# One core, a recurrence of 256 steps: W13's products directly behind W2's, and the b2 product in the slot of the idle product

## The chip, the cores and the metric

One core of one Trainium2 chip runs the whole program. The metric is device time in microseconds (us); a kernel's time is the median of its runs.

## The reference

Three layers follow one another on an input of 8 images of 16x16 tokens with 128 channels. Only the second and the third matter here.

```python
# layer 1: self-attention inside each image, residual         -> t (8, 256, 128)
# layer 2: a recurrence over the 256 tokens, 8 rows at a time, on h = layernorm(t)
def step(carry, ht):
    H_prev, H_prev_tilde = carry                               # the last 5 of each
    temp = jnp.tanh(H_prev @ W1 + (ht @ W2)[:, None, :] + H_prev_tilde @ W3)
    w_t = jax.nn.softmax(temp @ v, axis=1)
    ht_hat = jnp.sum(H_prev_tilde * w_t, axis=1)
    ht_tilde = ht + jax.nn.relu(ht_hat)
    ...                                                        # shift both windows by one
# t = t + ys
# layer 3: mixture of 8 experts on n = layernorm(t), top 2 by softmax(n @ Wr.T + br)
h = jax.nn.gelu(jnp.einsum('nd,edh->enh', xf, W1) + b1[:, None, :], approximate=False)
o = jnp.einsum('enh,ehd->end', h, W2) + b2[:, None, :]
y = jnp.einsum('ne,end->nd', comb, o)
# t = t + y
```

Each step of the recurrence needs the result of the step before, so the 256 steps cannot run side by side. The experts' work of a token needs only that token's result.

## The kernel before

All engines run code written out by hand: each has its own list of instructions, and semaphores tie the lists together. Nothing is reordered by a scheduler, so what stands first in an engine's code is issued first.

The first layer takes the first sixth of the time and is not touched. Then `over_tiles` walks 16 tiles of 16 steps each (`k` is the tile, `i` the step in it, `n` the step in all), and two more tiles that only finish the experts. While tile `k` of the recurrence runs, the experts of tile `k - 1` (and the last of `k - 2`) are worked off between its steps: one half of an expert (a unit) per step. So TensorE (PE in the profile) has in an ordinary step, in this order:

- two products of `C16` with W3's two halves. `C16` and `R2` are the two parts, high and low, of the step before's attended state. VectorE makes `C16` first, then `CC`, then `R2`;
- three products `Tp` by `nvp`, into the scores;
- two products of `R2` with W3 (they close the sum for the tanh, and release ScalarE's `Tf`, line 466);
- three products `hp` by `w2p`: W2's, which open the next step's sum in the other bank. They need no result of the step;
- the fold, line 731: `GF` by a constant matrix, float32, waits for ScalarE's `GF` (line 527);
- the score product, line 734: `Tf` by `vrep_ws`, float32, waits for `Tf`, and releases ScalarE's `th` (line 501), from which VectorE makes the next `C16`, `CC` and `R2`;
- three products `hp` by `w13p`: W13's, which add to the bank that W2's opened. They need no result of the step either;
- an idle product, line 743, whose result nobody reads: one of 384 columns where the step has a unit, three of 448 where it has none (all of tile 0 and the first seven steps of tile 1). It waits for `t1_ready`, as it writes into free columns of the bank that ScalarE reads for `Tf` and `Tp`;
- the unit: four products `xnT` by `f1p` (up), and the down product of the unit before, line 768, float32;
- `early_work`, in five of the sixteen steps: at `i` = 0, 2 and 11 a float32 transpose (lines 683, 686, 697), at 5 three small products, at 13 the b2 product (line 700), `combT` by `b2s`, float32. It waits for VectorE's copy of `combT` (line 959), which stands in VectorE's step 12, and VectorE adds its result in step 14 (`B2_STEP`).

Every f16 product is made of parts: a helper `product` issues the (high, high), (high, low) and (low, high) parts one behind the other, and all of them carry line 666. A float32 product is two instructions with two weight loads.

Of the kernel before, what the change touches and what calls it, by code (L numbers as in the profile page):

```python
# [53 lines left out]
W5 = WIN * B  # L54
W4 = OLD * B
HCOLS = (S + WIN) * B
B2_STEP = 14
EPS = 1e-5
WS = 64.0
WARM = 384  # L60
ALONE = 448
# [27 lines left out]
def build(nc, x, Wf, bf, Wg, bg, Wh, bh, Wv, bv, gamma, v, W1, W2, W3, Wr, br, F1, b1, F2, b2, consts, out):  # L89
# [4 lines left out]
    with ExitStack() as ctx:  # L94
# [115 lines left out]
        psA = bank[0:2]  # L210
# [5 lines left out]
        def hidden(k, u):  # L216

            return (psA if k >= TILES and u % 2 else [psH] * 2)[0][:, 0:P]
# [57 lines left out]
        def bc(ap, n=WIN):  # L276

            return ap.unsqueeze(1).to_broadcast([P, n, B])

        def in5(ap):  # L280
            return ap.rearrange("p (w b) -> p w b", b=B)
# [7 lines left out]
        def experts_step(k, base, i, last):  # L289


            j, jb = k - 1, base - TS
            j2, jb2 = k - 2, base - 2 * TS
            has, has2 = j >= 0 and not last, j2 >= 0
            unit = expert = None
            if i >= LEAD and has:
                unit = (j % 2, jb, i - LEAD)
            if i < LEAD and has2:
                unit = (j2 % 2, jb2, i - LEAD + UNITS)
            if i >= ACC_LAG and (i - ACC_LAG) % 2 == 0 and has:  # L300
                expert = (j % 2, jb, (i - ACC_LAG) // 2)
            if i < ACC_LAG and (i - ACC_LAG) % 2 == 0 and has2 and (i + TS - ACC_LAG) // 2 < E:
                expert = (j2 % 2, jb2, (i + TS - ACC_LAG) // 2)
            return ((j % 2, jb) if has else None), unit, expert
# [227 lines left out]
        def _(pe):  # L532
# [130 lines left out]
            def product(out, weight, data, start, stop, which=PRODUCTS):  # L663

                for n, (i, j) in enumerate(which):
                    mm = pe.matmul(out, weight[i], data[j], start=(start and n == 0),  # L666
                                   stop=(stop and n == len(which) - 1))
                return mm

            w2w, w3w, w13w, nvw = ([t[:, :] for t in w] for w in (w2p, w3p, w13p, nvp))  # L670

            def h_parts(k, i, steps):

                return [hp[j][:, k * TS + i:k * TS + i + steps, :].rearrange("p t b -> p (t b)") for j in range(2)]
# [3 lines left out]
            warm_in = hp[0][:, 0:ALONE // B, :].rearrange("p t b -> p (t b)")  # L678

            def early_work(i, par, jb):  # L680
                if i == 0:
                    pe.wait_ge(t2_done, jb + TS)
                    pe.transpose(psT[:, 0:P], t2T[:, :, :].rearrange("p b t -> p (b t)"), ident).then_inc(tok_ps, TS)
                if i == 2:
                    pe.wait_ge(xn_done, jb + TS)
                    pe.transpose(psT[:, 0:P], xn[:, :], ident).then_inc(xn_ps, TS)
                if i == 5:

                    pe.wait_ge(xnT_done, jb + TS)
                    pe.wait_ge(xnT2_done, jb + TS)  # L690
                    for n, (i3, j2) in enumerate(PRODUCTS):
                        mm = pe.matmul(psT[:, 0:E], xnT[j2][par][:, :], wrp[i3][:, :], start=(n == 0),
                                       stop=(n == len(PRODUCTS) - 1))
                    mm.then_inc(lg_ps, TS)
                if i == 11:
                    pe.wait_ge(comb_done, jb + TS)
                    pe.transpose(psT[:, 0:P], comb[par][:, :], ident).then_inc(ct_ps, TS)  # L697
                if i == 13:
                    pe.wait_ge(ct_done, jb + TS)
                    pe.matmul(psT[:, 0:P], combT[:, :], b2s[:, :], start=True, stop=True).then_inc(b2_ps, TS)  # L700

            def tile(k, base, steps, chain):
                for i in range(steps):
                    first = k == 0 and i == 0
                    n = base + i
                    p = (i - 1) % 2
                    early, unit, _ = experts_step(k, base, i, k > TILES)
                    q = i % 2
                    if chain and not first:

                        relu = [bc(C16[p][:, :, 1]), bc(R2[p][:, :])]
                        pe.wait_ge(r1_ready, n)
                        product(in5(psA[p][:, 0:W5]), w3w, relu, False, False, FIRST_PART)

                        pe.wait_ge(t2_ready, n)
                        product(psS[p][:, 0:W4], nvw, [Tp[j][1 - p][:, B:W5] for j in range(2)], True, False)

                        pe.wait_ge(r2_ready, n)
                        product(in5(psA[p][:, 0:W5]), w3w, relu, False, True, SECOND_PART).then_inc(projected, 1)
                    if chain:  # L720

                        if first:

                            pe.wait_ge(t1_ready, 1)
                        product(psA[q][:, 0:W5], w2w, h_parts(k, i + 1, WIN), True, False)
                    if chain and not first:

                        pe.wait_ge(f_ready, n)
                        if n == 1:
                            pe.wait_ge(g_ready, 1)  # L730
                        pe.matmul(psS[p][:, 0:W4], fold_w, GF[1 - p][:, :], start=False, stop=False)  # L731

                        pe.wait_ge(tf_ready, n + 1)
                        pe.matmul(psS[p][:, 0:W4], vrep_ws[:, :], Tf[p][:, 0:W4], start=False, stop=True).then_inc(score_ready, 1)  # L734
                    if chain:
                        product(in5(psA[q][:, 0:W5]), w13w, [bc(h) for h in h_parts(k, i, 1)],
                                False, False)

                    if chain and not first:
                        pe.wait_ge(t1_ready, n + 1)  # L740
                        for _ in range(1 if unit else 3):
                            cols = WARM if unit else ALONE
                            pe.matmul(psA[p][:, 64:64 + cols], w2w[0], warm_in[:, 0:cols], start=True, stop=True)  # L743

                    _, before, _ = (experts_step(k, base, i - 1, k > TILES) if i else
                                    experts_step(k - 1, base - TS, TS - 1, k - 1 > TILES))
                    if before and not (k >= TILES and unit):
                        pe.wait_ge(gelu_done, before[1] + before[2] + 1)
                    elif before:

                        pe.wait_ge(gelu_done, before[1] + before[2] + (1 if k == TILES and i == 0 else 0))
                    if unit:
                        jp, jb, u = unit
                        if not before:
                            if k == 1 and u == 0:
                                pe.wait_ge(f1_lo, UNITS)
                            else:
                                pe.wait_ge(gelu_done, jb + u)
                        product(hidden(k, u), [f1p[m][:, u * P:(u + 1) * P] for m in range(2)],
                                [xnT[m][jp][:, :] for m in range(2)], True, True, ALL_PRODUCTS).then_inc(up_ps, 1)  # L760
                    if before:
                        jp, jb, u = before
                        e, half = u // HH, u % HH
                        pe.wait_ge(gelu_done, jb + u + 1)
                        if half == 0 and not (k == 1 and e < 2):

                            pe.wait_ge(acc_done, jb + 2 * (e - 2) + 2)
                        mm = pe.matmul(psO[e % 2][:, 0:D], hid[u % 2][:, :], f2[:, u, :],  # L768
                                       start=(half == 0), stop=(half == HH - 1))
                        if half == HH - 1:  # L770
                            mm.then_inc(down_ps, 2)
                    if early:
                        early_work(i, *early)

            over_tiles(pe, tile)

        @block.vector
# [299 lines left out]
```

## Time and profile before

| | |
|---|---|
| median of 3 runs | 555.17 us (552.11 to 556.45) |
| the profiled execution | 558.15 us |
| its span, first to last instruction | 556.4 us |
| TensorE, busy | 534.8 us (96%) |
| TensorE, weight loads | 446.2 us (80%) |
| VectorE, busy | 420.4 us (76%) |
| ScalarE, busy | 424.4 us (76%) |
| GpSimd, busy | 81.4 us (15%) |
| mean granted TensorE clock | 0.922 |

In the rows, PE is TensorE's matmul, PEld its weight load, DVE VectorE, ACT ScalarE, POOL GpSimd. A row of the timeline gives the start in us from the span's start, how long the group took, the engine, the line, the operation with the tiles that it writes and reads, and how many instructions of one kind are drawn together. The record of a matmul lasts from its issue to its result; matmuls overlap in the array, so the starts, not the lengths, tell how fast TensorE issues them. The kernel's buffers have numbers that the rows leave out.

### The profile page before, as it was taken

The page shows a single profiled execution, that of the slowest core. Times are in us where ns is not written, and L with a number is a line of the kernel's source. Part 1 is how long each engine was busy: PE and PEld are TensorE (multiplying, and loading weights), DVE is VectorE, ACT ScalarE, POOL GpSimd, SP SyncE. Part 2 cuts the span into 40 slices and gives each one's busy share as a digit, 9 for nine tenths or more (in the row PEclk, how much of TensorE's full clock was granted, in tenths as well). Part 3 has the DMA queues.
Part 4 walks back from the last instruction along what each step waited for, and adds up shares of the span by engine and source line. Part 5 has one row for each costly group of instructions (what it writes and reads, how often), then busy time and mean ns, then how long its engine had stood idle before and what let it go on. Part 6 is the DMA issues. An engine that isn't in the chain of part 4 may idle for free. (4 is left out here: it accounts for less than half of the span.)

```text
span 556.4 us, 20404 instructions
## 1 busy us (share of the span) xinstructions
PE 534.8 (96%) x6521; PEld 446.2 (80%) x6521; DVE 420.4 (76%) x2791; ACT 424.4 (76%) x2190; POOL 81.4 (15%) x232
## 2 busy tenths in 40 slices
PE   6999879999999999999999999999999999999986
PEld 4455425668898898999999989999999899989875
DVE  3456565887788888888888888888888888888852
ACT  3225555668888888888888888888888888888853
POOL 2010000011111111111111111111111111111111
PEclk9555555999999999999999999999999999999989
DMA  8100000000000000000000000000000000000000
GB/s 227 28 2 1 0 1 1 4 2 2 3 8 4 8 2 8 2 8 2 8 2 8 3 7 4 8 2 8 2 8 2 9 2 7 4 6 4 6 2 11
DMA packets 7514, 5.89 MB, mean 11 GB/s; under 512 B 1216, under 2 KB 6896, under 8 KB 7408
## 3 DMA queue, kind: packets, MB, share of 16 engines
q1 hardware_dynamic: 6784, 4.57, 3.0%
q8 instruction: 52, 0.85, 0.7%
q14 instruction: 54, 0.44, 0.3%
q10 hardware_dynamic: 528, 0.03, 0.1%
q0 software_dynamic: 96, 0.00, 0.0%
HBM read 3.55 MB, written 1.05 MB: 8 GB/s over the span
## 5 line engine op out<-in xcount | busy, mean ns | idle before, releaser
L970 DVE TENSOR_TENSOR_SCAN CC<-th,DE 128x16 f32<-128x16 f32 x510 | 115.5, 226 | 1.0 <-issue 1.0
L768 PE MATMUL bank<-f,hid 128*128 128x128 f32 x512 | 114.0, 304 | 0.9 <-ACT hid L472 0.6
L527 ACT ACTIVATE GF<-Z,cst 64x32 f32<-64x32 f32 x255 | 105.3, 413 | 7.4 <-ACT Z L508 0.4
L731 PE MATMUL bank<-GF,cst 128*128 128x32 f32 x510 | 104.6, 288 | 0.3
L734 PE MATMUL bank<-Tf,vrep_ws 128*128 128x32 f32 x510 | 104.2, 287 | 0.0
L472 ACT ACTIVATE hid<-bank,b1T 128x128 f32<-128x128 f32 x256 | 95.0, 372 | 7.8 <-PE bank L666 7.0
L666 PE MATMUL bank<-xnT,f1p 128*128 128x128 f16 x1024 | 99.2, 219 | 0.6 <-ACT hid L472 0.6
L743 PE MATMUL bank<-hp,w2p 128*128 128x384 f16 (+1 forms) x299 | 93.4, 337 | 0.0
L731 PEld LDWEIGHTS bank<-GF,cst 128*128 128x128 f32 x510 | 76.7, 190 | 16.9 <-ACT GF L527 0.5
L666 PEld LDWEIGHTS bank<-xnT,f1p 128*128 128x128 f16 x1024 | 78.3, 97 | 10.6 <-ACT hid L472 0.8
L768 PEld LDWEIGHTS bank<-f,hid 128*128 128x128 f32 x512 | 78.1, 193 | 2.4 <-issue 1.8
L734 PEld LDWEIGHTS bank<-Tf,vrep_ws 128*128 128x128 f32 x510 | 76.8, 190 | 2.9
L501 ACT ACTIVATE th<-bank 128x8 f32<-128x8 f32 x255 | 45.6, 179 | 42.7 <-PE bank L734 11.1
L974 DVE SCALAR_TENSOR_TENSOR DE<-CC,yh 128x40 f32<-128x40 f32 x508 | 77.3, 194 | 0.6 <-issue 0.6
L970 DVE TENSOR_TENSOR_SCAN C<-th,DE 128x16 f16<-128x16 f32 x255 | 48.9, 192 | 36.8 <-ACT th L501 30.4
L1009 DVE TENSOR_TENSOR Tp<-Tf,Tp 128x40 f16<-128x40 f32 x255 | 50.6, 198 | 24.9 <-ACT Tp L467 16.6
L466 ACT ACTIVATE Tf<-bank 128x40 f32<-128x40 f32 x256 | 52.2, 204 | 20.8 <-PE bank L666 11.2
L666 PEld LDWEIGHTS bank<-hp,w13p 128*128 128x128 f16 x768 | 61.0, 126 | 0.0
L666 PE MATMUL bank<-hp,w2p 128*128 128x40 f16 x771 | 59.2, 180 | 1.3 <-issue 0.9
L666 PE MATMUL bank<-hp,w13p 128*128 128x40 f16 x768 | 60.0, 181 | 0.0
L666 PE MATMUL bank<-Tp,nvp 128*128 128x32 f16 x765 | 57.8, 176 | 0.0
L508 ACT ACTIVATE Z<-th 64x24 f32<-64x24 f32 x255 | 56.9, 223 | 0.0
(148 smaller groups left out, 994.5 us busy)
## 6 DMA issues: line engine op xcount, KB each, us to landing
x_tok<-in_x_dram SPq DMA_DIRECT2D x4, 256.0 KB, 4.3
f<-in_L_ffn_W_dram SPq DMA_DIRECT2D x1, 1024.0 KB
out_dram<-acc SPq DMA_DIRECT2D x16, 64.0 KB
w<-in_L_attn_W_dram SPq DMA_DIRECT2D x3, 64.0 KB, 4.0
cst<-shape_constants_dram SPq DMA_DIRECT2D x1, 148.5 KB, 2.4
wfg<-in_L_conv_Wf_dram ACTq DMA_DIRECT2D x1, 8.0 KB, 2.6
wfg<-in_L_conv_Wg_dram ACTq DMA_DIRECT2D x1, 8.0 KB, 3.0
bhc<-in_L_conv_bh_dram POOLq DMA_DIRECT2D x1, 0.1 KB, 3.3
```

What stands on the lines that cost most here:

```text
L466: act.activation(Tf[p][:, :], psA[p][:, 0:W5], ACT.Tanh, scale=1 / WS).then_inc(tf_ready, 1)
L472: act.activation(hid[u % 2][:, :], hidden(k, u), ACT.Gelu, bias=b1T[:, u:u + 1], scale=1 / WS).then_inc(gelu_done, 1)
L508: act.activation(Z[p][:, 0:W4 - B], th[p][0:NODES, B:W4, 1], ACT.Abs).then_inc(z_ready, 1)
L527: act.activation(GF[p][0:NODES, :], Z[p][:, :], ACT.Tanh, bias=half_nodes, scale=half_nodes).then_inc(f_ready, 1)
L666: mm = pe.matmul(out, weight[i], data[j], start=(start and n == 0), stop=(stop and n == len(which) - 1))
L731: pe.matmul(psS[p][:, 0:W4], fold_w, GF[1 - p][:, :], start=False, stop=False)
L734: pe.matmul(psS[p][:, 0:W4], vrep_ws[:, :], Tf[p][:, 0:W4], start=False, stop=True).then_inc(score_ready, 1)
L743: pe.matmul(psA[p][:, 64:64 + cols], w2w[0], warm_in[:, 0:cols], start=True, stop=True)
L768: mm = pe.matmul(psO[e % 2][:, 0:D], hid[u % 2][:, :], f2[:, u, :], start=(half == 0), stop=(half == HH - 1))
L970: return dve.tensor_tensor_scan(flat[0], flat[1], flat[2], 0.0, ALU.mult, ALU.add)
L974: return dve.scalar_tensor_tensor(DE[to][:, :, side].rearrange("p (w b) -> p w b", b=B), CC[frm][:, B:W5 + B, 1].rearrange("p (w b) -> p w ...
L1009: dve.tensor_tensor(Tp[1][p][:, :], Tf[p][:, :], Tp[0][p][:, :], ALU.subtract).then_inc(t2_ready, 1)
```

## The change

W13's three products move up, from behind the score product to directly behind W2's three, so they now stand ahead of the fold. At the step `i` = 13 of each tile with a recurrence (`B2_STEP - 1`), the b2 product is issued where the idle product stood, and the idle product of that step is left out; in the tiles without a recurrence it stays where it was.

```diff
                         product(psA[q][:, 0:W5], w2w, h_parts(k, i + 1, WIN), True, False)
+                        product(in5(psA[q][:, 0:W5]), w13w, [bc(h) for h in h_parts(k, i, 1)],
+                                False, False)
...
-                    if chain:
-                        product(in5(psA[q][:, 0:W5]), w13w, [bc(h) for h in h_parts(k, i, 1)],
-                                False, False)
...
                         pe.wait_ge(t1_ready, n + 1)
-                        for _ in range(1 if unit else 3):
-                            cols = WARM if unit else ALONE
-                            pe.matmul(psA[p][:, 64:64 + cols], w2w[0], warm_in[:, 0:cols], start=True, stop=True)
+                        if early and i == B2_STEP - 1:
+                            early_work(i, *early)
+                        else:
+                            for _ in range(1 if unit else 3):
+                                cols = WARM if unit else ALONE
+                                pe.matmul(psA[p][:, 64:64 + cols], w2w[0], warm_in[:, 0:cols], start=True, stop=True)
...
-                    if early:
+                    if early and not (chain and i == B2_STEP - 1):
                         early_work(i, *early)
```

TensorE's list over the step `i` = 13 of a tile, before. The first row closes the sum for the tanh, `hp` by `w2p` at line 666 is W2, `hp` by `w13p` is W13, line 731 the fold, 734 the score product, 743 the idle product, 666 with `f1p` the up products, 768 the down product, 700 the b2 product:

```order
466 L666 MATMUL bank<-R,w3p 128x40 x2
467 L666 MATMUL bank<-hp,w2p 128x40 x3
468 L731 MATMUL bank<-GF,cst 128x32
469 L734 MATMUL bank<-Tf,vrep_ws 128x32
470 L666 MATMUL bank<-hp,w13p 128x40 x3
471 L743 MATMUL bank<-hp,w2p 128x384
472 L666 MATMUL bank<-xnT_1,f1p 128x128 x4
473 L768 MATMUL bank<-f,hid 128x128
474 L700 MATMUL bank<-b2s,combT 128x128
475 L666 MATMUL bank<-C,w3p 128x40 x2
```

The same stretch after the change (lines 733, 736 and 770 are the old 731, 734 and 768):

```order
465 L666 MATMUL bank<-R,w3p 128x40 x2
466 L666 MATMUL bank<-hp,w2p 128x40 x3
467 L666 MATMUL bank<-hp,w13p 128x40 x3
468 L733 MATMUL bank<-GF,cst 128x32
469 L736 MATMUL bank<-Tf,vrep_ws 128x32
470 L700 MATMUL bank<-b2s,combT 128x128
471 L666 MATMUL bank<-xnT_1,f1p 128x128 x4
472 L770 MATMUL bank<-f,hid 128x128
473 L666 MATMUL bank<-C,w3p 128x40 x2
```

W13's row has gone up past the fold and the score product, the b2 row has gone up past the unit, and the idle row is gone. In the other fifteen steps only W13's row moves. The step behind it, as it stands after the change, is such a step:

```order
474 L666 MATMUL bank<-Tp_0,nvp 128x32 x3
475 L666 MATMUL bank<-R,w3p 128x40 x2
476 L666 MATMUL bank<-hp,w2p 128x40 x3
477 L666 MATMUL bank<-hp,w13p 128x40 x3
478 L733 MATMUL bank<-GF,cst 128x32
479 L736 MATMUL bank<-Tf,vrep_ws 128x32
480 L745 MATMUL bank<-hp,w2p 128x384
```

Its idle product, now line 745, stands directly behind the score product. No other engine's list changes.

## Rows read from the trace of the kernel before

**Rows 1.** The page: busy time by engine, and the idle product's group.

```profile
PE 534.8 (96%) x6521; PEld 446.2 (80%) x6521; DVE 420.4 (76%) x2791; ACT 424.4 (76%) x2190; POOL 81.4 (15%) x232
...
L743 PE MATMUL bank<-hp,w2p 128*128 128x384 f16 (+1 forms) x299 | 93.4, 337 | 0.0
```

**Rows 2.** Windows: stretch, length, busy time by engine, granted clock (PEclk).

```profile
core 0: us, PE busy (x) PEld busy (x) DVE busy (x) ACT busy (x) POOL busy (x), PEclk, DMA share, GB/s
88.00:97.40 9.40, 9.40 (x79) 6.73 (x76) 6.29 (x43) 4.91 (x28) 0.00 (x0) 0.50 0.00 0
97.40:537.70 440.30, 436.60 (x6096) 389.26 (x6094) 362.30 (x2582) 373.14 (x2055) 70.09 (x199) 1.00 0.02 5
```

**Rows 3.** Timeline of an ordinary step (tile 6, `i` = 9), all engines.

```profile
271.12 0.17 DVE L1031 SCALAR_TENSOR_TENSOR R<-CC,C 128x8 f16<-128x8 f32 x1
...
271.15 0.41 ACT L527 ACTIVATE GF<-Z,cst 64x32 f32<-64x32 f32 x1
...
271.35 0.22 PE L666 MATMUL bank<-R,w3p 128*128 128x40 f16 x2
271.39 0.15 PEld L666 LDWEIGHTS bank<-hp,w2p 128*128 128x128 f16 x3
...
271.60 0.20 ACT L466 ACTIVATE Tf<-bank 128x40 f32<-128x40 f32 x1
...
271.62 0.30 PEld L731 LDWEIGHTS bank<-GF,cst 128*128 128x128 f32 x2
...
271.79 0.37 ACT L472 ACTIVATE hid<-bank,b1T 128x128 f32<-128x128 f32 x1
271.86 0.30 PEld L734 LDWEIGHTS bank<-Tf,vrep_ws 128*128 128x128 f32 x2
...
271.99 0.24 PEld L666 LDWEIGHTS bank<-hp,w13p 128*128 128x128 f16 x3
...
272.10 0.23 PE L666 MATMUL bank<-hp,w13p 128*128 128x40 f16 x3
...
272.18 0.32 PE L743 MATMUL bank<-hp,w2p 128*128 128x384 f16 x1
...
272.31 0.18 ACT L501 ACTIVATE th<-bank 128x8 f32<-128x8 f32 x1
272.35 0.38 PE L666 MATMUL bank<-xnT,f1p 128*128 128x128 f16 x4
...
272.52 0.19 DVE L970 TENSOR_TENSOR_SCAN C<-th,DE 128x16 f16<-128x16 f32 x1
...
272.83 0.17 DVE L1031 SCALAR_TENSOR_TENSOR R<-CC,C 128x8 f16<-128x8 f32 x1
```

**Rows 4.** Timeline behind a transpose (tile 6, `i` = 3).

```profile
260.89 0.17 DVE L1031 SCALAR_TENSOR_TENSOR R<-CC,C 128x8 f16<-128x8 f32 x1
...
261.14 0.20 PE L666 MATMUL bank<-R,w3p 128*128 128x40 f16 x2
...
261.38 0.20 ACT L466 ACTIVATE Tf<-bank 128x40 f32<-128x40 f32 x1
...
262.61 0.17 DVE L1031 SCALAR_TENSOR_TENSOR R<-CC,C 128x8 f16<-128x8 f32 x1
```

**Rows 5.** Timeline around the b2 product (tile 6, `i` = 13 and 14).

```profile
278.44 0.28 DVE L959 COPY combT<-bank 128x128 f32<-128x128 f32 x1
...
278.89 0.18 PEld L666 LDWEIGHTS bank<-hp,w13p 128*128 128x128 f16 x1
...
279.72 0.17 DVE L1031 SCALAR_TENSOR_TENSOR R<-CC,C 128x8 f16<-128x8 f32 x1
279.74 0.39 PE L700 MATMUL bank<-b2s,combT 128*128 128x128 f32 x2
...
280.09 0.20 PE L666 MATMUL bank<-R,w3p 128*128 128x40 f16 x2
...
280.33 0.20 ACT L466 ACTIVATE Tf<-bank 128x40 f32<-128x40 f32 x1 [0.17 <-PE bank L666]
...
281.56 0.17 DVE L1031 SCALAR_TENSOR_TENSOR R<-CC,C 128x8 f16<-128x8 f32 x1
```

## The prediction

> **What bounds the kernel now.** I read the page's busy times first. TensorE is busy 96% of the span [rows 1], which looks like a kernel bound by TensorE. But a matmul's record runs from its issue to its result, so this share also counts time in which nothing could be issued. The windows come next: from 97.40 to 537.70 us the granted clock is 1.00, which is the 2.4 GHz level, and before that, from 88.00 to 97.40, it is 0.50, the 1.2 GHz level [rows 2]. Nearly all of the recurrence runs in the first of these stretches, so I look there at one step in the timeline.
>
> In that step I follow the chain that closes on itself, from one `R` to the next [rows 3]. `R` starts at 271.12 and ends 0.17 later. Its product is issued at 271.35, 0.06 behind that end. `Tf` starts at 271.60 and ends at 271.80. The score product's load starts at 271.86, again 0.06 behind. `th` starts at 272.31, `C` at 272.52, the next `R` at 272.83. The sum is 0.23 + 0.25 + 0.26 + 0.45 + 0.21 + 0.31 = 1.71 us. Each link is a duration and a semaphore's way of 0.05 to 0.06, and none is TensorE working off a queue. So an ordinary step is bound by this chain of latencies and not by TensorE's work, and what is taken from TensorE there brings nothing.
>
> There are steps where TensorE is late, and they are seen by comparing the same distance. Behind a transpose [rows 4], the product of `R` (started at 260.89) is issued at 261.14, 0.25 later where 0.23 was ordinary; `Tf` starts 0.49 behind `R`, ordinary 0.48; and the step is 1.72 long. Behind the b2 product [rows 5], whose two halves are issued from 279.74 on, after the `R` of 279.72 has already started, the product of that `R` comes at 280.09, 0.37 behind it. `Tf` starts 0.61 behind `R`, and the step is 281.56 - 279.72 = 1.84 long. So the b2 product costs 0.13 us in the step behind it (0.61 - 0.48, and 1.84 - 1.71 says the same), and a transpose 0.01 to 0.02.
>
> **The change, part by part.**
>
> *W13 ahead of the fold: what it costs.* W2's three loads start at 271.39 and their group ends at 271.54; with a load's record of 0.10 that leaves 0.05 between the first and the third, 0.025 each, so TensorE has issued them at 271.39 + 3 x 0.025 = 271.47 [rows 3]. W13's are the same kind of product and now follow an f16 product too, so they take another 0.08, until 271.54. The fold waits for `GF`, which ends at 271.15 + 0.41 = 271.56 and is seen by TensorE at 271.62. The cover is 0.07 to 0.08 us of waiting that is there in any case. If it were gone there is a second one. The fold's two float32 loads take as long as the score product's: from its load at 271.86 to W13's first matmul at 272.10 there are 0.24, less W13's own load of 0.025 leaves 0.22. So the fold is through at 271.62 + 0.22 = 271.84, and the score product starts at 271.86 because of `Tf`. The fold may come 0.02 to 0.03 later before the chain notices. Cost: nothing, in some 250 steps.
>
> *W13 away from behind the score product: what it brings.* The idle product's matmul starts 0.08 behind W13's first (272.10 to 272.18). The product that follows the score product's float32 loads takes W13's start, so the idle product, the unit and any transpose come 0.08 earlier. The up products would start at 272.27 instead of 272.35. They wait for the ScalarE activation that reads their bank (`hid`): it ends at 271.79 + 0.37 = 272.16, plus 0.05, which is earlier. In an ordinary step TensorE then only waits 0.08 longer for `C`: no gain. Behind the transposes (`i` = 1, 3 and 12; the transposes stand in 0, 2 and 11) the lateness of 0.01 to 0.02 goes, since 0.08 is more than it. These are 14 + 14 + 15 = 43 steps (in tile 1 the first two have no unit in front and are not late), so 0.4 to 0.9 us; I take 0.6.
>
> *The b2 product in the idle product's place.* The idle product holds TensorE from 272.18 to 272.35, 0.17 us [rows 3]. Without it and with W13 gone, the last work of step 13 ends 0.17 + 0.08 = 0.25 us earlier. The lateness of the product of `R` behind it is 0.37 - 0.23 = 0.14 [rows 5]. So all of it goes and 0.11 is left over: 15 tiles x 0.13 = 2.0 us. The new place asks for `combT` earlier: its copy ends at 278.44 + 0.28 = 278.72, plus 0.06 is 278.78, and TensorE comes there at 278.89, where W13's first load stands now [rows 5]. A margin of 0.11, so no wait. Its result is wanted by VectorE a step later and is there sooner than before.
>
> *The stretch at half clock.* From 88.00 to 97.40 TensorE is busy in all 9.40 us [rows 2]. These are four steps of tile 0 with three idle products each. There TensorE is the bound, and the change moves work inside its round without taking any away: 0.
>
> *The tail* has no recurrence, and its order stays: 0. It has short changes of clock of its own, which can move by a microsecond in either direction when all of it starts earlier. I give that to the range.
>
> Sum: 0.6 + 2.0 = 2.6 us less. Against the profiled execution that is 558.15 - 2.6 = 555.5 us. That execution lies 3.0 us above the median of 555.17, so for the median I say 555.17 - 2.6 = 552.6 us, 0.5% less. Bounds of the sum: 0 if nothing of the lateness is recovered, and 43 x 0.02 + 15 x 0.14 = 3.0 us if all is.
>
> **The rivals.**
>
> *W13 delays the fold* (the other side, slower). This holds if TensorE uses the wait for `GF` for something that the trace shows as waiting, namely the load of the fold's constant matrix. One float32 load takes half of 0.22, 0.11 us. Before, W2's are through at 271.47 and such a load would be over at 271.58, ahead of 271.62, for free. After, it would begin at 271.54 and be over at 271.65, 0.03 us late, and with the score product's own load prefetched in the same way the lateness would reach the chain in full. Then 240 steps x 0.03 = 7.2 us are lost and 2.6 won: 4.6 slower, 559.8 us. It decides from the point at which TensorE is ready for the fold later than `GF` plus 0.05. Against it: the fold's load is recorded at 271.62, as late as its matmul could be, and the score product takes the full 0.24 from its load to the next matmul although its matrix is constant too. A matrix loaded ahead would save half of that.
> By the Trainium skill (TensorE: Matmul & The Clock Gate, step-by-step part of "What happens when you issue a matmul") TensorE pulls weight loads ahead of running matmuls in its queue. By that rule this rival would hold; the trace speaks against it for a load whose product waits for a semaphore.
>
> *Only half of it works.* b2 in its new place, directly behind the score product, waits for `combT` in the tiles where VectorE has lost time, or `R` is late behind b2 for a reason other than TensorE's queue. The gain is then 0 to 1 us: 554.7 us. For it: the margin of 0.11 is small. Against it: the copy hangs on the same chain as the score product, so both shift together.
>
> *More than the sum.* If 0.015 us of the 0.08 came through in each of some 240 ordinary steps, 3.6 us more would be won: 549.0 us. Against it: in ordinary steps the product of `R` already follows its `R` by 0.06, so there is nothing for TensorE to catch up.
>
> *The clock falls.* The idle product is there to keep TensorE active; one of 16 is taken away, and the wait ahead of `C` grows by 0.08. A step at the low level costs 2.35 us (four in 9.40), 0.64 more than 1.71. Twenty such steps would cost 13 us: 565 us. Against it: what replaces it is a float32 product of 128 columns in the same slot, and in the whole stretch at 1.00 the other steps keep theirs.
>
> **How the numbers follow.** The forecast (2 to 3 us less) has 0.70, the delayed fold 0.08, half of it 0.12, more than the sum 0.08, the clock 0.02. Single runs of before spread over 4.3 us (552.11 to 556.45), so the median of a few has an uncertainty of 1 to 2 us in itself. The range takes in the forecast, the half and most of the spread: 549.5 to 557.0. Less than 1% (5.6 us) is about what a measurement of this kernel can tell from no change. Below 549.6 lies "more than the sum" and a part of the spread: 0.10. Above 560.7 lie the clock and some of the delayed fold: 0.05. Within 1%: 0.85.
>
> **What the profile of the changed kernel would show.** In an ordinary step: W13's loads directly behind W2's, the fold's load still 0.05 to 0.06 behind the end of `GF`, the score product's 0.06 behind the end of `Tf`, and 1.71 from `R` to `R`; the idle product's matmul where W13's first stood, 0.24 behind the score product's load. In step 14 the product of `R` 0.23 behind its `R` and 1.71 in place of 1.84; in step 3, 1.71 in place of 1.72. The idle product's group counts 299 - 15 = 284. I am wrong if the fold's load stands more than 0.06 behind the end of `GF` in ordinary steps, if the b2 product's load stands behind a wait for `combT`, or if the granted clock shows 0.50 between 97 and 535 us.

## The result, and the profile after

| | before | after |
|---|---|---|
| median of 22 runs each | 554.63 us (549.26 to 560.54) | 549.98 us (545.54 to 557.57) |
| ratio | | 0.9917 (95%: 0.9889 to 0.9944) |
| span of the profiled execution | 556.4 us | 548.3 us |
| TensorE, busy | 534.8 us | 520.6 us |
| distance from the first `R` to the last | 443.2 us | 440.8 us |

Each ratio, here and below, compares only the runs that lie within 1.5% of the fastest of their kernel, so it need not be the quotient of the two medians.

The changed kernel is 0.8% faster. Its median lies inside the range, only 0.5 us above the lower edge, and 2.6 us below the 552.6 of the forecast. The loop accounts for 2.4 us of the gain, close to the 2.6 of the sum. The spans of the two traces are 8.1 us apart, and most of this has nothing to do with the change, as the groups of `R` show, with the starts of their first and last instructions (first before, then after):

```profile
L1031 DVE SCALAR_TENSOR_TENSOR R<-CC,C x255: 166/167/169, 89.6 to 532.8; 128x8 f16<-128x8 f32 x128
...
L1033 DVE SCALAR_TENSOR_TENSOR R<-CC,C x255: 166/167/170, 84.9 to 525.7; 128x8 f16<-128x8 f32 x128
```

So 4.7 us were gone before the loop had begun. There the granted clock differs from one execution to the next, in either kernel. The windows of the changed kernel's trace (columns as in [rows 2]) show the first layer at a mean of 0.64 to 0.74, where the trace before has 0.50 throughout from 20 us on, and a tail without a stretch at half clock (mean 1.00; the trace before has 0.89 in 23.60 us):

```profile
20.00:40.00 20.00, 19.56 (x59) 9.84 (x58) 12.09 (x39) 9.31 (x26) 1.42 (x2) 0.64 0.00 1
40.00:60.00 20.00, 15.02 (x50) 7.96 (x50) 13.04 (x39) 11.23 (x28) 2.06 (x3) 0.74 0.00 0
60.00:84.90 24.90, 17.64 (x72) 7.77 (x73) 13.66 (x49) 13.36 (x30) 2.07 (x3) 0.66 0.00 1
...
92.30:525.70 433.40, 430.91 (x6056) 387.39 (x6054) 360.96 (x2575) 370.77 (x2048) 68.07 (x195) 1.00 0.02 5
525.70:548.30 22.60, 15.41 (x149) 12.79 (x148) 7.38 (x30) 9.64 (x29) 4.47 (x13) 1.00 0.03 7
```

Inside the loop the clock is 1.00 from 92.30 us on, much as in [rows 2]. Here is the ordinary step that answers to [rows 3], with the same columns (tile 6, `i` = 9):

```profile
265.32 0.17 DVE L1033 SCALAR_TENSOR_TENSOR R<-CC,C 128x8 f16<-128x8 f32 x1
...
265.35 0.41 ACT L527 ACTIVATE GF<-Z,cst 64x32 f32<-64x32 f32 x1
...
265.54 0.22 PE L666 MATMUL bank<-R,w3p 128*128 128x40 f16 x2
265.58 0.15 PEld L666 LDWEIGHTS bank<-hp,w2p 128*128 128x128 f16 x3
...
265.66 0.15 PEld L666 LDWEIGHTS bank<-hp,w13p 128*128 128x128 f16 x3
...
265.80 0.20 ACT L466 ACTIVATE Tf<-bank 128x40 f32<-128x40 f32 x1
...
265.81 0.30 PEld L733 LDWEIGHTS bank<-GF,cst 128*128 128x128 f32 x2
...
266.05 0.30 PEld L736 LDWEIGHTS bank<-Tf,vrep_ws 128*128 128x128 f32 x2
...
266.30 0.33 PE L745 MATMUL bank<-hp,w2p 128*128 128x384 f16 x1
...
267.02 0.17 DVE L1033 SCALAR_TENSOR_TENSOR R<-CC,C 128x8 f16<-128x8 f32 x1
```

W13's loads stand 0.08 behind W2's. The fold's load still comes 0.05 behind the end of `GF` (265.76), and the score product's 0.05 behind the end of `Tf` (266.00). From `R` to `R` there are 1.70 us, the old step less rounding. The idle product's matmul starts 0.25 behind the score product's load, where W13's first stood. The idle product's group counts 284, as forecast.

The steps around the b2 product answer to [rows 5] (tile 6, `i` = 13 and 14):

```profile
272.62 0.28 DVE L961 COPY combT<-bank 128x128 f32<-128x128 f32 x1
...
273.16 0.30 PEld L700 LDWEIGHTS bank<-b2s,combT 128*128 128x128 f32 x2
273.19 0.47 PE L700 MATMUL bank<-b2s,combT 128*128 128x128 f32 x2
...
273.49 0.39 PE L666 MATMUL bank<-xnT,f1p 128*128 128x128 f16 x4
...
273.91 0.17 DVE L1033 SCALAR_TENSOR_TENSOR R<-CC,C 128x8 f16<-128x8 f32 x1
...
273.99 0.21 PE L666 MATMUL bank<-C,w3p 128*128 128x40 f16 x2
...
274.14 0.22 PE L666 MATMUL bank<-R,w3p 128*128 128x40 f16 x2
...
275.62 0.17 DVE L1033 SCALAR_TENSOR_TENSOR R<-CC,C 128x8 f16<-128x8 f32 x1
```

The product of `R` stands 0.23 behind its `R` (0.37 before) and the step is 1.71 long (1.84 before). `combT` is ready at 272.90, and the b2 load starts at 273.16: no wait. But the b2 product fills the slot for 0.30 us, from 273.19 to the first up product at 273.49. I come back to this 0.30.

Step 3, behind a transpose, answers to [rows 4]: the product of `R` is issued at 255.32, 0.22 behind its `R`, and the step is 1.71 long.

```profile
255.10 0.17 DVE L1033 SCALAR_TENSOR_TENSOR R<-CC,C 128x8 f16<-128x8 f32 x1
...
256.81 0.17 DVE L1033 SCALAR_TENSOR_TENSOR R<-CC,C 128x8 f16<-128x8 f32 x1
```

Comparing the two traces step by step says where the loop's gain lies. The first 16 distances hold the steps at half clock, and are 0.4 us shorter in all; there the trace before has three steps of 2.4 us and the one after has two. From the 17th `R` on the loop is 2.1 us shorter: 1.9 in step 14 of the tiles, and 0.45 in steps 3 and 12 together, less small differences elsewhere.

### The profile page after: what moved, and what is told of

It is laid out like the page before. It is cut to its first block and busy times, and to the rows that moved or that the text cites. A ratio compares the mean times of both kernels' runs of the same rounds, so it can differ in the third digit from the quotient of the medians.

```text
span 548.3 us, 20374 instructions
## 1 busy us (share of the span) xinstructions
PE 520.6 (95%) x6506; PEld 440.4 (80%) x6506; DVE 420.1 (77%) x2791; ACT 423.9 (77%) x2190; POOL 81.4 (15%) x232
## 5 line engine op out<-in xcount | busy, mean ns | idle before, releaser
L745 PE MATMUL bank<-hp,w2p 128*128 128x384 f16 (+1 forms) x284 | 89.1, 340 | 0.0
L666 PEld LDWEIGHTS bank<-xnT,f1p 128*128 128x128 f16 x1024 | 70.5, 98 | 8.8 <-ACT hid L472 0.8
L666 PE MATMUL bank<-hp,w13p 128*128 128x40 f16 x768 | 58.8, 179 | 0.0
L666 PE MATMUL bank<-R,w3p 128*128 128x40 f16 x510 | 55.6, 186 | 1.4 <-DVE R L1033 1.1
```

## The experiments

The theory: the ordinary step is a chain of latencies, W13's products fill a wait in it for nothing, and the gain comes from TensorE no longer being late behind the transposes and the b2 product. Each half of the change was first run alone.

### One half at a time

`w13_only` is the kernel before with only this:

```diff
                         product(psA[q][:, 0:W5], w2w, h_parts(k, i + 1, WIN), True, False)
+                        product(in5(psA[q][:, 0:W5]), w13w, ...)
...
-                    if chain:
-                        product(in5(psA[q][:, 0:W5]), w13w, ...)
```

> W13's products move up behind W2's; the b2 product and all idle products stay where they were. My theory: only lateness of TensorE at the product of R is recovered, 0.08 us in each late step. Behind a transpose the step goes from 1.72 to 1.71 us; behind the b2 product (step 14) from 1.84 to about 1.76, since 0.14 of lateness less 0.08 leaves 0.06. Sum 0.6 + 15 x 0.08 = 1.8 us less from the first R to the last (443.2 us before, so 441.4). Rival, the product ahead of the fold is not free: the fold's load would stand more than 0.06 behind the end of GF in ordinary steps and the distance would be 443.2 or more. Rival, the move brings more than the late steps: ordinary steps would be under 1.70.

Measured: ratio 0.9917 (0.9877 to 0.9957). Its trace around step 14:

```profile
277.77 0.17 DVE L1030 SCALAR_TENSOR_TENSOR R<-CC,C 128x8 f16<-128x8 f32 x1
...
279.53 0.17 DVE L1030 SCALAR_TENSOR_TENSOR R<-CC,C 128x8 f16<-128x8 f32 x1
```

The step is 279.53 - 277.77 = 1.76 long, as forecast, and `R` goes from 88.9 to 529.9, a distance of 441.0 (expected 441.4). Of these 2.3 us less, 0.7 lie in the first 16 distances, where this trace has two steps at half clock and the trace before three, and 1.6 behind them, where 1.8 were expected. So the first theory holds for this half in step 14; that the whole distance came out below the expected one is the clock.

`b2_only` is the kernel before with only this:

```diff
                         pe.wait_ge(t1_ready, n + 1)
+                        if early and i == B2_STEP - 1:
+                            early_work(i, *early)
+                        else: ...                              # the idle products, as before
...
-                    if early:
+                    if early and not (chain and i == B2_STEP - 1):
                         early_work(i, *early)
```

> The b2 product takes the idle product's place in step 13; W13's products stay behind the score product. My theory: the 0.17 us of the idle product are more than the 0.14 of lateness, so step 14 goes from 1.84 to 1.71, 15 x 0.13 = 2.0 us less from the first R to the last (441.2 us); steps behind a transpose stay at 1.72. Rival, the b2 product waits for combT in its new place: step 14 stays above 1.75 and the b2 load stands 0.06 behind the end of the copy.

Measured: ratio 0.9937 (0.9895 to 0.9978), 83.3 to 525.4, a distance of 442.1, which is 0.9 more than expected. The trace:

```profile
272.35 0.47 PE L700 MATMUL bank<-b2s,combT 128*128 128x128 f32 x2
...
272.66 0.39 PE L666 MATMUL bank<-xnT,f1p 128*128 128x128 f16 x4
...
272.99 0.17 DVE L1034 SCALAR_TENSOR_TENSOR R<-CC,C 128x8 f16<-128x8 f32 x1
274.75 0.17 DVE L1034 SCALAR_TENSOR_TENSOR R<-CC,C 128x8 f16<-128x8 f32 x1
```

The step is 1.76 long, where the sum had said 1.71. There is no wait for `combT`: its copy ends at 271.99, and the b2 product follows W13's directly. The slot is too long: from 272.35 to 272.66 the b2 product takes 0.30 to 0.31 us. In its old place it took 0.22, from 279.74 in [rows 5] to the product of `C` behind it. These are rows of the kernel before:

```profile
279.63 0.30 PEld L700 LDWEIGHTS bank<-b2s,combT 128*128 128x128 f32 x2
...
279.96 0.21 PE L666 MATMUL bank<-C,w3p 128*128 128x40 f16 x2
```

In the old place the first of the two float32 loads starts at 279.63, just when the second half of the down product (128 columns) is issued, and 0.11 ahead of its own matmul at 279.74. So it runs beside the down product. In the new place it stands behind a product of 32 or 40 columns, which covers only 0.02 to 0.03 of it. So the swap takes away 0.17 and adds 0.08 to 0.09: a net 0.08, and of a lateness of 0.14 some 0.06 is left.

Two more kernels ask whether place or work counts. `b2_keep_idle` is `b2_only` with the idle product kept in step 13, ahead of the b2 product:

```diff
+                        for _ in range(1 if unit else 3): ...        # the idle product, as before
+                        if early and i == B2_STEP - 1:
+                            early_work(i, *early)
```

> The b2 product stands in its new place, but the idle product of that step is issued ahead of it as well; W13's products stay where they were. So the place is changed and TensorE's work is not. My theory (what counts is how much TensorE has to do before the next product of R): step 14 stays at 1.84, the distance from the first R to the last stays at 443.2. Rival (the place itself matters, because what stood last was the b2 product right ahead of the recurrence's products): step 14 falls to 1.71 and the distance to 441.2.

Measured: ratio 1.0008 (0.9955 to 1.0061), 83.0 to 525.8, a distance of 442.8, and around step 14:

```profile
272.24 0.38 PE L700 MATMUL bank<-b2s,combT 128*128 128x128 f32 x2
...
272.46 0.39 PE L666 MATMUL bank<-xnT,f1p 128*128 128x128 f16 x4
...
272.72 0.17 DVE L1033 SCALAR_TENSOR_TENSOR R<-CC,C 128x8 f16<-128x8 f32 x1
...
274.55 0.17 DVE L1033 SCALAR_TENSOR_TENSOR R<-CC,C 128x8 f16<-128x8 f32 x1
```

The step is 1.83 us long. The place by itself brings nothing; TensorE's work ahead of the product of `R` is what counts. These rows also settle where the 0.08 comes from. The b2 product stands in its new place here too, but behind the idle product of 384 columns, and it takes 0.22 (272.24 to 272.46), as in the old place. So the extra length depends on the product ahead of it and not on the place in the step.

`drop_idle13` is the kernel before without the idle product of step 13, with the b2 product where it always was:

```diff
-                        for _ in range(1 if unit else 3):
+                        for _ in range((1 if unit else 3) if i != B2_STEP - 1 or not early else 0):
```

> The idle product of step 13 is dropped, and nothing else is changed: the b2 product stays last in its step, W13's products stay behind the score product. My theory: as good as giving the b2 product its place, step 14 at 1.71, 441.2 us from the first R to the last. Rival (the place matters): step 14 stays above 1.75.

Measured: ratio 0.9958 (0.9909 to 1.0007), 83.0 to 525.4, a distance of 442.4. My expectation was wrong: step 14 is 274.37 - 272.58 = 1.79 us long.

```profile
271.54 0.37 ACT L472 ACTIVATE hid<-bank,b1T 128x128 f32<-128x128 f32 x1
...
271.86 0.23 PE L666 MATMUL bank<-hp,w13p 128*128 128x40 f16 x3
...
272.06 0.38 PE L666 MATMUL bank<-xnT,f1p 128*128 128x128 f16 x4
...
272.58 0.17 DVE L1031 SCALAR_TENSOR_TENSOR R<-CC,C 128x8 f16<-128x8 f32 x1
...
274.37 0.17 DVE L1031 SCALAR_TENSOR_TENSOR R<-CC,C 128x8 f16<-128x8 f32 x1
```

W13's last product is issued at about 271.91, and the up products stand until 272.06. They wait for `hid`, whose activation reads the bank that they write: it ends at 271.91, and the first up product goes 0.15 behind it. A semaphore's way is 0.05 to 0.06 elsewhere; why it is 0.15 here is not shown. In the code the up product now stands behind two waits, one directly after the other, which may be the reason. So of 0.17 us taken away only 0.04 arrive. That was a new theory, and `w13_drop13` puts it against the first sum. It is `w13_only` with the same idle product dropped.

> W13's products behind W2's, and the idle product of step 13 dropped with nothing in its place; the b2 product stays last. Theory from the trace of drop_idle13: without something in the slot, the up products stand waiting for ScalarE to have read their bank (hid), and start 0.14 us behind its end whatever is taken away ahead of them. Then taking W13 away as well brings nothing more: step 14 stays at 1.79 us, as in drop_idle13. Rival, my first sum (each product taken away counts in full, 0.17 + 0.08 against a lateness of 0.14): step 14 at 1.71.

```profile
271.44 0.37 ACT L472 ACTIVATE hid<-bank,b1T 128x128 f32<-128x128 f32 x1
...
271.95 0.38 PE L666 MATMUL bank<-xnT,f1p 128*128 128x128 f16 x4
...
272.48 0.17 DVE L1030 SCALAR_TENSOR_TENSOR R<-CC,C 128x8 f16<-128x8 f32 x1
...
274.27 0.17 DVE L1030 SCALAR_TENSOR_TENSOR R<-CC,C 128x8 f16<-128x8 f32 x1
```

Measured: ratio 0.9979 (0.9937 to 1.0021), 83.0 to 525.2, a distance of 442.2. The step is 1.79 long again and the up products start 0.14 behind the end of `hid` (271.81). Although 0.25 us of work is gone ahead of them, nothing more than in `drop_idle13` arrives. This shows what the b2 product is good for in the slot: it does useful work in a time most of which has to pass in any case. From the score product's load to the first up product there are 0.45 us here with nothing between, and 0.55 in the changed kernel with the b2 product between. So the b2 product costs 0.10 there, against 0.22 at the end of the step.

### Is the wait ahead of the fold really free?

To the changed kernel, idle f16 products of 40 columns were added ahead of W2's, in every step (`ahead3`; six in `ahead6`):

```diff
+                        for _ in range(3):
+                            pe.matmul(psA[q][:, 64:64 + W5], w2w[0], warm_in[:, 0:W5], start=True, stop=True)
                         product(psA[q][:, 0:W5], w2w, h_parts(k, i + 1, WIN), True, False)
```

> The changed kernel, with three more idle f16 products of 40 columns directly ahead of W2's in every step. They take 0.08 us, so TensorE is ready for the fold at the very moment at which GF lets it go. My theory (W13's products are free because they fill a wait): still about 1.71 us in an ordinary step, 441 us from the first R to the last. Rival (the wait ahead of the fold is used for its weight load): W13's products have used it up already, and three more cost 0.03 to 0.08 us per step, 448 to 460 us.

> The changed kernel with six such idle products ahead of W2's. My theory: the fold comes 0.07 to 0.08 us behind its release, the second cover takes 0.03 of it, and 0.05 reaches the chain: 1.75 us in an ordinary step and 441 + 250 x 0.05 = 453 us from the first R to the last. Rival (no second cover, the fold is on the chain): 0.08 in each step, 460 us. Rival (TensorE is far from the chain): 441 us.

`ahead3`: 83.1 to 521.7, a distance of 438.6. The fold's load (first fence) comes 0.06 behind the end of `GF`, directly behind W13's:

```profile
261.46 0.41 ACT L527 ACTIVATE GF<-Z,cst 64x32 f32<-64x32 f32 x1
...
261.85 0.15 PEld L666 LDWEIGHTS bank<-hp,w13p 128*128 128x128 f16 x3
...
261.93 0.30 PEld L735 LDWEIGHTS bank<-GF,cst 128*128 128x128 f32 x2
```

`ahead6`: 84.9 to 535.5, a distance of 450.6, ratio 1.0145 (1.0091 to 1.0198):

```profile
267.85 0.41 ACT L527 ACTIVATE GF<-Z,cst 64x32 f32<-64x32 f32 x1
...
268.30 0.20 ACT L466 ACTIVATE Tf<-bank 128x40 f32<-128x40 f32 x1
...
268.39 0.30 PEld L735 LDWEIGHTS bank<-GF,cst 128*128 128x128 f32 x2
268.61 0.30 PEld L738 LDWEIGHTS bank<-Tf,vrep_ws 128*128 128x128 f32 x2
```

With three more nothing is lost in an ordinary step. With six the fold comes at 268.39 instead of 268.26 + 0.05 = 268.31, and the score product 0.06 to 0.07 later than `Tf` (268.50) plus 0.05. An ordinary step is then 1.76 us long, 0.05 to 0.06 more, where the expectation had 1.75 (453 us; measured 450.6, mostly because no step of this execution ran at half clock: the distance is 12.0 more than that of `ahead3`, which had none either). So there is no hidden use of the wait: neither did W13's products cost anything, nor did three more. The distance of `ahead3` is even 2 us shorter than that of the changed kernel; its clock had risen at 80.3, before the loop began, and it has none of the two or three first steps of 2.4 us that the traces of the kernel before and of the changed kernel show. From the 17th `R` on it agrees with the changed kernel: 410.4 us, against 410.6 and 410.4 in the two traces of that one, and 412.7 in the kernel before.

### The clock

`no_idle_units` is the changed kernel without any idle product in the steps that have a unit:

```diff
-                            for _ in range(1 if unit else 3):
+                            for _ in range(0 if unit else 3):
```

> The changed kernel without any idle product in the steps that have a unit. Theory (the chain of latencies bounds the step, TensorE has room, and the f16 and float32 products that are left keep the clock): granted clock 1.00 from 100 to 520 us, 1.70 to 1.71 per step, 440 to 441 us from the first R to the last. Rival of the prediction (the idle products hold the clock): stretches at 0.50 inside the loop, steps of 2 us and more in them, and a time longer by 5 to 100 us.

Measured: 693.84 us median (670.33 to 698.34). The windows show the stretch ahead of the fall and the one behind it:

```profile
97.20:134.70 37.50, 36.64 (x435) 25.34 (x436) 31.05 (x225) 26.72 (x156) 2.43 (x6) 1.00 0.01 3
134.70:680.80 546.10, 544.78 (x5460) 528.41 (x5460) 336.23 (x2372) 349.24 (x1911) 69.23 (x194) 0.50 0.01 4
```

Soon after the steps with a unit begin, the granted clock goes to 0.50, the 1.2 GHz level, and stays there to the end of the loop, although TensorE's records cover nearly all of the time. An ordinary step is then 2.25 us long. My theory (what is left keeps the clock) is wrong by 144 us; the rival's mechanism is right. By the Trainium skill (TensorE: Matmul & The Clock Gate, the part on the HAM clock gate), activity releases the throttle and the low level is the default. The trace agrees in this: with the idle products the loop holds 1.00 [rows 2], and without them it falls to 0.50. The records of TensorE cover 544.78 of 546.10 us in that stretch all the same.

### What lies outside the loop

`after_again` is the changed kernel once more.

> The changed kernel once more. What the loop gains was read from one trace: 443.2 us from the first to the last R before, 440.8 after. The measured medians are 4.6 us apart, 2 more than the loop. Theory: those 2 us are the clock in the first layer and in the tail, which falls differently from one execution to the next and has nothing to do with the change. Then this trace shows 440 to 441.5 us between the first and the last R again, step 14 at 1.71, while the place of the first R (84.9 in the first trace) and the tail may differ by microseconds. Rival: the change also shortens what lies outside the loop; then the first R comes near 85 and the tail is under 23 us again.

Measured: median 551.25 us, ratio 0.9985 (0.9943 to 1.0026), 83.3 to 524.2, a distance of 440.9. The loop repeats to 0.1 us, while the ratio does not: two comparisons of one kernel, whose intervals only just touch, at 0.9943 to 0.9944. By its medians the first gives 4.6 us. Both kernels' times spread over 11 to 13 us with the clock of the first layer, and the median of a dozen runs moves with how many of them had it low. Taken together, the changed kernel has a mean of 551.8 us in 34 runs and the kernel before 554.8 in 126: 3.0 less (0.5%), with standard errors of 0.7 and 0.3. Compared at equal granted clock (a straight line through all runs for which it is known, 104 of before and 34 of after), it is 2.7 us, standard error 0.3. That agrees with the loop's 2.4. `b2_keep_idle`, whose loop gains nothing, has its first `R` at 83.0 too, so the early start is not the change. The tail is not settled: 23.6 us before, 22.6 after, 22.7 in `after_again`, but 23.5 in `w13_only` and 23.1 in `ahead3` with the same code there. It differs by whether a stretch at half clock falls into it.

If the first layer is slower for want of clock, idle products in its waits should help. `head_idle` is the changed kernel with this:

```diff
                     project_out(i - 2)
+                    pe.wait_ge(ones_set, 1)
+                    for _ in range(3):
+                        pe.matmul(bank[4][:, 0:BURST], ones16[:, 0:P], ones16[:, :], start=True, stop=True)
```

> The changed kernel with three idle products of 512 columns behind each projection of the first layer's output, into a bank that is free there and in a stretch in which TensorE waits over 2 us. Aim: hold the clock in the first layer. Theory (executions differ by the clock of the first layer): the granted clock between 20 and 90 us is over 0.9 in every execution, the first R comes at 80 us or earlier, and the times fall to 540 to 545 us and lie closer together. Rival (VectorE and ScalarE bound the first layer and the clock only goes along): the clock rises and the first R stays at 84 to 85 us. Rival (the idle products stand in the way): the first R comes later than 85 us in executions with the same clock.

Measured: median 548.5 us (543.45 to 553.45), ratio to the kernel before 0.9909 (0.986 to 0.9959), 80.8 to 521.5. The windows of its trace:

```profile
20.00:40.00 20.00, 20.00 (x53) 8.62 (x52) 9.77 (x30) 6.77 (x21) 0.73 (x1) 0.58 0.01 1
40.00:60.00 20.00, 17.02 (x78) 8.66 (x76) 16.11 (x49) 15.49 (x37) 2.77 (x4) 1.00 0.00 0
```

In the middle window the clock is 1.00 where the changed kernel has 0.74. I had expected it to be held everywhere, and it is not: 0.58 between 20 and 40 us. The first `R` comes 4.1 us earlier than in the first trace of the changed kernel and 2.5 earlier than in the second. `head_idle2` does more of the same (five in place of three behind the last two projections, four ahead of the last one, and nine in place of six in the last burst):

> As head_idle, with more idle products where its trace still shows TensorE waiting over 1 us ahead of the loop: five instead of three behind the last two projections, four ahead of the last one, and nine instead of six in the last burst ahead of the loop. Theory: the clock holds at 1.00 until the loop begins, no step of the loop is over 2.2 us (two or three of them were), the first R comes at 77 to 80 us, 438.6 to 440 us from the first R to the last, and the mean is 1 to 3 us below that of head_idle. Rival (they stand in the way while the clock is low): the first R comes later than 81 us.

Measured: median 550.6 us (544.51 to 555.89), ratio 0.9948 (0.9906 to 0.999), 84.8 to 523.8, a distance of 439.0. No step of the loop is over 2.2 us, as expected, but the first `R` comes at 84.8, later than with fewer idle products and at clocks of 0.83 and 0.86 from 40 us on. With a mean of 550.0 us (standard error 1.1, on a chip on which the kernel before had 552.9) more of them is not shown to be better. `head_idle_again` repeats the first version:

> head_idle once more, since its twelve times (mean 548.4 us) were set against 34 of the changed kernel (mean 551.8) taken partly on another day of the same chip, and head_idle2, which does more of the same, had a mean of 550.0. Theory (the idle products hold the clock up in the first layer, and that is worth 2 to 4 us): a mean of 547.5 to 550 us, no run above 556, against a mean near 553 to 555 of the kernel before in the same hour. Rival (the first twelve were lucky in where the clock stood): a mean of 551 to 552.5 us with runs of 556 to 558 among them, as the changed kernel has.

Measured: median 548.5 us (545.46 to 556.16), ratio 0.9904 (0.9862 to 0.9947), mean 549.3 against 555.2 of the kernel before in the same session. Two of its twelve runs are at 556, so it does not hold the clock every time. (The sessions ran on four different chips, not on one as this expectation supposed; each had its own runs of the kernel before.) Over both, `head_idle` has a mean of 548.8 us in 24 runs, 3.0 below the changed kernel (standard errors of 0.7 each) and 6.0 below the kernel before. It is the fastest of the kernels that were run, ahead of both. Its loop is that of the changed kernel (a distance of 440.7), and its `R` begins earlier.

## Why the prediction was right, and where steps of it were not

- **An ordinary step is a chain of latencies.** Shown: 1.70 us before and after, and `ahead3` adds work to every step without lengthening it.
- **W13 ahead of the fold costs nothing; a cover of 0.07 to 0.08, then a second of 0.02 to 0.03.** Shown by `ahead3` (the first just used up) and `ahead6` (0.08 late at the fold, 0.05 to 0.06 in the step). The rival in which the fold's weight load is pulled ahead is refuted: it would have cost 0.03 a step in the changed kernel already, and more in `ahead3`.
- **W13 away from behind the score product brings 0.08 in late steps.** Shown: `w13_only` has 1.76 in step 14.
- **Behind the transposes 0.6 us, in 43 steps.** This term was too large. Steps 3 and 12 gave 0.45 us together, in 28 or 29 steps 0.016 each. Step 1 gave nothing: there the product of `R` does come earlier (0.25 behind `R` before, 0.23 after), but the step is 1.76 long in both traces (284.96 to 286.72, and 279.02 to 280.78), as VectorE starts `C` 1.43 behind `R` in both, where 1.39 is ordinary. The count had taken in 14 steps in which another engine is the late one.
- **The b2 product in the idle product's place.** This step failed in its size: "the last work of step 13 ends 0.17 + 0.08 = 0.25 us earlier". Measured, the product of `C` stands 0.08 behind `R` instead of 0.24 [rows 5]: 0.16 earlier. The term that was missing is the b2 product's own length, 0.30 in the new place and 0.22 in the old, as its first float32 load has nothing to hide under. The lateness was 0.14, so the 0.16 of both halves together are just enough, and 1.9 of the 2.0 us came in, with 0.02 to spare and not 0.11. That it was enough is luck: the prediction did not know of the 0.08. `b2_only`, for which I had expected the full 0.13 per tile, brought 0.08.
- **The half-clock steps and the tail at 0.** The loop's 2.4 us stand 0.2 off the sum of 2.6, but that closeness is partly luck: 0.4 of them lie in the steps at half clock of these two executions, and 2.1 behind them (2.3 in `after_again`). Both vary from one execution to the next, and that is where the time measured first, 549.98, lies further from 554.63 than the loop explains.
- **More than the sum**, at 549.0, is the rival nearest to the 549.98 measured first, and yet its mechanism is refuted: the median ordinary step is 1.70 in both kernels. What lies beyond the loop's gain is the clock outside it.
- **The clock rival** was priced at 13 us. It did not happen in the change, with 1 of 16 idle products gone. `no_idle_units` shows how much more it can cost when all of them are gone: once fallen, the clock did not come back for the rest of the loop, and 144 us were lost.

## What to carry to other kernels

Where a loop is bound by a chain between engines, look for the steps in which an engine's queue is late on that chain, and price a move only by them; independent products belong into a wait that exists in any case. A product taken away counts only as far as the next one's own wait: check what it will wait for instead. And a float32 product costs what its neighbours fail to hide: the b2 product takes 0.22 us behind a product of 128 or 384 columns, 0.30 behind one of 32 or 40.

## What the hardware showed that I had not expected

- Without the idle products (384 columns in each step) the loop ran at a granted clock of 0.50 for 546 us, with TensorE busy 544.78 us of 546.10 by its records: 694 us in place of 550.
- Three idle products of 512 columns behind each output projection of the first layer brought 3.0 us. A few more of them did not bring more.
- The same float32 product took 0.30 us behind a narrow product and 0.22 behind a wide one, in the same place of the step.
- In single steps of the loop VectorE or ScalarE is late by 0.1 to 0.3 us; these are the same steps in both kernels. I did not look into the cause.
